# Head of a Mamba-2 layer kernel: x laid out by partition, squares on two engines, the first token half taken through dt by itself

**Trace summary.** The page is one execution under the profiler, slowest core; times in us unless marked ns, Lnnn a source line. Parts: engine busy times, 40 slices in busy tenths (PEclk is TensorE's granted clock), DMA queues, the critical chain, the costliest instruction groups (busy, mean ns, idle before and its releaser), DMA issues.

```text
span 790.3 us, 12123 instructions; the slowest of 8 cores (785.3 to 790.4 us)
## 1 busy us (share of the span) xinstructions
PE 760.4 (96%) x4366; PEld 645.3 (82%) x4382; DVE 537.3 (68%) x769; ACT 476.8 (60%) x726; POOL 456.3 (58%) x331
## 2 busy tenths in 40 slices
PE   5999999999999999999999999999999999996896
PEld 5777888888888888888888888888888888785784
DVE  2798766676766877586847776686757776578533
ACT  4867567574848466565748565666658474746440
POOL 4543857585746666584838666484748565557300
PEclk9999999999999999999999999999999999999899
DMA  6402033223242114023232214213222323015920
GB/s 169 157 18 74 23 84 103 72 81 94 52 124 81 57 38 148 27 80 94 81 94 81 67 34 141 52 55 94 86 89 80 84 58 113 27 35 152 304 97 13
DMA packets 35002, 67.52 MB, mean 85 GB/s; under 512 B 5096, under 2 KB 5480, under 8 KB 34944
## 3 DMA queue, kind: packets, MB, share of 16 engines
q1 hardware_dynamic: 34944, 66.76, 28.6%
HBM read 66.38 MB, written 0.36 MB: 84 GB/s over the span
## 4 chain that ended last, share of the span: by engine, by line
PE 82%; DVE 7%; issue 6%; ACT 2%; DMA 2%; SPq 1%; POOL 0%; POOLq 0%; DVEq 0%; ACTq 0%
PE proj L1218 47%; PE misc L1218 15%; PE turn L1330 7%; PE misc L1360 4%; DVE conv L958 2%; PE misc L1382 2%; PE misc L1384 2%; PE misc L1383 2%; PE misc L1367 2%; DMA w_raw<-in_w 2%; DVE mix L1055 1%; PE misc L1373 1%; PE misc L1307 1%; PE misc L1351 1%; DVE e_t L948 0%
## 5 line engine op out<-in xcount | busy, mean ns | idle before, releaser
L958 DVE SCALAR_TENSOR_TENSOR conv<-proj,par,conv 128x1023 f32<-128x1023 f32 (+2 forms) x216 | 276.6, 1281 | 137.0 <-ACT conv L714 131.8
L1218 PE MATMUL proj<-h_hi,w_hi 128*128 128x512 f32 x584 | 243.0, 416 | 1.8 <-DVE h_lo L934 1.4
L1218 PE MATMUL proj<-h_hi,w_lo 128*128 128x512 f32 x584 | 230.7, 395 | 0.0
L1218 PE MATMUL proj<-h_lo,w_hi 128*128 128x512 f32 x584 | 230.6, 395 | 0.0
L541 POOL TENSOR_TENSOR w_lo<-w_raw,w_hi 128x512 fp32r<-128x512 f32 x72 | 94.6, 1314 | 215.6 <-ACT w_hi L665 215.5
L714 ACT ACTIVATE conv<-proj,par 128x1024 f32<-128x1024 f32 x72 | 86.9, 1206 | 108.0 <-PE proj L1218 108.0
L570 POOL TENSOR_TENSOR hs_lo<-hs_f,hs_hi 128x896 fp32r<-128x896 f32 x63 | 134.9, 2141 | 9.3 <-ACT hs_hi L748 8.6
L1218 PEld LDWEIGHTS proj<-h_hi,w_hi 128*128 128x128 f32 x584 | 109.7, 188 | 28.8 <-issue 4.2
L1218 PEld LDWEIGHTS proj<-h_hi,w_lo 128*128 128x128 f32 x584 | 109.6, 188 | 26.5
L1218 PEld LDWEIGHTS proj<-h_lo,w_hi 128*128 128x128 f32 x584 | 109.9, 188 | 25.0 <-issue 3.4
L720 ACT ACTIVATE conv<-conv 128x1024 f32<-128x1024 f32 x72 | 76.3, 1060 | 68.0 <-DVE conv L958 67.3
(11 more groups left out here) (181 smaller groups left out, 1138.3 us busy)
## 6 DMA issues: line engine op xcount, KB each, us to landing
w_raw<-in_w SPq DMA_DIRECT2D x72, 256.0 KB, 4.6
g_raw<-in_w SPq DMA_DIRECT2D x64, 256.0 KB, 4.2
wo_raw<-out_w SPq DMA_DIRECT2D x60, 256.0 KB, 2.8
f_raw<-w_ffn SPq DMA_DIRECT2D x11, 768.0 KB, 12.6
xs<-x SPq DMA_DIRECT2D x4, 512.0 KB, 7.9
w_c<-in_w SPq DMA_DIRECT2D x8, 256.0 KB, 4.5
w_raw<-out_w SPq DMA_DIRECT2D x4, 256.0 KB, 6.2
mix<-in_w SPq DMA_DIRECT2D x1, 256.0 KB, 10.8
```

The costliest lines, as they stand in the source:

```text
L958: nc.vector.scalar_tensor_tensor(dst[:, back:], src[:, 0:TOKENS - back], tap_col(g, ct, TAPS - 1 - back), dst[:, back:], ALU.mult, ALU.add)\
L1218: ins = nc.tensor.matmul(out_ap, lhs[a](i), rhs[b](i), start=j == 0, stop=j == len(products) - 1)
```

**Timings so far.**

| what | before |
|---|---|
| time, median of the runs | 791.46 us |
| fastest run | 790.88 us |
| span of the profiled execution (slowest core) | 790.3 us |
| spans of the 8 cores in it | 785.3 to 790.4 us |
| TensorE busy | 760.4 us, 96% |
| VectorE, ScalarE, GpSimd busy | 537.3, 476.8, 456.3 us |
| TensorE busy in 0 to 20.5 us, 34.3 to 60 us | 15.87, 24.02 us |
| TensorE busy in 120 to 700 us | 580.00 of 580 us |
| granted TensorE clock in 8 to 12, 12 to 16, 16 to 20, 20 to 24 us | 0.84, 0.50, 0.81, 1.00 |
| DMA share and rate in 0 to 20.5 us | 0.82, 233 GB/s |

**Task.**

```python
h = x * rsqrt(mean(x * x, axis=-1) + EPS) * norm_w
proj = einsum('bsd,od->bso', h, in_proj_w)          # gate 8192, hidden 8192, B 1024, C 1024, dt 128
gate, hBC, dt = proj[..., :8192], proj[..., 8192:18432], proj[..., 18432:]
hBC = silu(causal_conv(hBC, conv_w, conv_b))        # 4 taps
dt = softplus(dt + dt_bias)
A = -exp(A_log)
# scan over tokens in chunks of 128 with decays exp(cumsum(A * dt)), inputs hidden * dt
# y = scan + D * hidden, then y * silu(gate), RMS norm per group, out_proj, residual
x = layernorm(x + block(x))
x = layernorm(x + ffn(x))                           # int weights, silu(gate) * up, down
```

**Patch.**

- The host lays x out by partition, [128, 8, 512], so that a pair of chunks is 4 KB in one piece for each partition in place of two of 2 KB.
- The queue of SyncE loads the dt weight between the second and the third x pair. The four small loads (norm_w, dt_bias, A_log, D) go out on ScalarE's queue instead, ahead of its squares.
- ScalarE squares the even chunks, VectorE the odd ones.
- ScalarE copies (rounds) the dt weight right behind its squares; weight tile 0 is copied at the half, weight tile 1 after it.
- TensorE turns half 0, runs its products with ones, takes half 0 through the dt projection, turns half 1, and goes on to project(0, 0). The dt projection of half 1 follows behind that. VectorE normalizes half 1 after the last h_lo of half 0.

```diff
...
@@ -395,14 +396,10 @@
 
         @block.sync
         def _(sp):
-            x_v = x.rearrange("(c p) d -> p c d", p=P)
             for i in range(4):
-                sp.dma_start(xs[:, 2 * i:2 * i + 2, :], x_v[:, 2 * i:2 * i + 2, :]).then_inc(x_loaded[i], 16)
-            sp.dma_start(norm_w_cols, norm_w).then_inc(small_loaded, 16)
-            sp.dma_start(dt_bias_col, dt_bias).then_inc(small_loaded, 16)
-            sp.dma_start(a_row[:, :], a_log.partition_broadcast(P)).then_inc(small_loaded, 16)
-            sp.dma_start(d_row[:, :], d_heads.partition_broadcast(P)).then_inc(small_loaded, 16)
-            sp.dma_start(dtw_raw, in_w[DT_ROW, :, :]).then_inc(dtw_loaded, 16)
+                if i == 2:
+                    sp.dma_start(dtw_raw, in_w[DT_ROW, :, :]).then_inc(dtw_loaded, 16)
+                sp.dma_start(xs[:, 2 * i:2 * i + 2, :], x[:, 2 * i:2 * i + 2, :]).then_inc(x_loaded[i], 16)
 
             def load_tile(n):
                 g = n // GROUP_TILES
@@ -647,12 +644,16 @@
         @block.scalar
         def _(act):
 
-            for c in range(CHUNKS):
-                act.wait_ge(x_loaded[c // 2], 16)
-                nc.scalar.activation(u_t[:, c % 2 * 512:c % 2 * 512 + 512], xs[:, c, :], ACT.Square,
-                                     accum_out=sum_sq[:, c:c + 1]).then_inc(xsq_ready, 1)
-                if c:
-                    act.wait_ge(xsq_ready, c)
+            act.dma_start(norm_w_cols, norm_w).then_inc(small_loaded, 16)
+            act.dma_start(dt_bias_col, dt_bias).then_inc(small_loaded, 16)
+            act.dma_start(a_row[:, :], a_log.partition_broadcast(P)).then_inc(small_loaded, 16)
+            act.dma_start(d_row[:, :], d_heads.partition_broadcast(P)).then_inc(small_loaded, 16)
+            for i in range(CHUNKS // 2):
+                act.wait_ge(x_loaded[i], 16)
+                if i >= 2:
+                    act.wait_ge(xsq_act, i - 1)
+                nc.scalar.activation(u_t[:, i % 2 * HALF:i % 2 * HALF + HALF], xs[:, 2 * i, :], ACT.Square,
+                                     accum_out=sum_sq[:, 2 * i:2 * i + 1]).then_inc(xsq_act, 1)
             act.wait_ge(small_loaded, 64)
 
             def split_hi(n):
@@ -667,13 +668,12 @@
 
             act.wait_ge(dtw_loaded, 16)
             nc.scalar.activation(flat(w_hi[:, dtw_slot, :, :]), dtw_raw, ACT.Copy).then_inc(dtw_hi, 1)
-            split_hi(0)
 
 
             for j in range(2 * K_TILES):
                 hf, t = j // K_TILES, j % K_TILES
                 if j == K_TILES:
-                    split_hi(1)
+                    split_hi(0)
                 act.wait_ge(xT_done, j + 1)
                 if hf:
                     nc.scalar.activation(h_own[:, t, :], x_bank[j % 4][:, HALF - C_COLS:], ACT.Copy,
@@ -682,8 +682,8 @@
                                      scale=norm_w_cols[:, t:t + 1]).then_inc(hhi_ready, 1)
 
 
+            split_hi(1)
             nc.scalar.activation(a_row[:, :], a_row[:, :], ACT.Exp).then_inc(sp_act, 1)
-            act.wait_ge(xsq_ready, CHUNKS)
             for hf in range(2):
                 part = slice(hf * HALF, (hf + 1) * HALF)
                 act.wait_ge(dt_done, hf + 1)
@@ -908,8 +908,17 @@
 
         @block.vector
         def _(dve):
+            def odd_squares(hf):
+                for i in range(2 * hf, 2 * hf + 2):
+                    dve.wait_ge(x_loaded[i], 16)
+                    if i >= 2:
+                        dve.wait_ge(xsq_dve, i - 1)
+                    nc.vector.scalar_tensor_tensor(ln_t[:, i % 2 * HALF:i % 2 * HALF + HALF], xs[:, 2 * i + 1, :], 1.0, xs[:, 2 * i + 1, :],
+                                                   ALU.mult, ALU.mult, accum_out=sum_sq[:, 2 * i + 1:2 * i + 2]).then_inc(xsq_dve, 1)
+
             def mean_squares(hf):
-                dve.wait_ge(xsq_ready, 4 * hf + 4)
+                dve.wait_ge(xsq_act, 2 * hf + 2)
+                dve.wait_ge(xsq_dve, 2 * hf + 2)
                 part = sum_sq[:, 4 * hf:4 * hf + 4]
                 nc.vector.tensor_scalar(part, part, 1.0 / D_MODEL, EPS, ALU.mult, ALU.add).then_inc(xms_ready, 1)
 
@@ -918,16 +927,17 @@
                 for c in range(4 * hf, 4 * hf + 4):
                     nc.vector.tensor_scalar(xs[:, c, :], xs[:, c, :], rstd_x[:, c:c + 1], None, ALU.mult).then_inc(xn_ready, 1)
 
+            odd_squares(0)
             mean_squares(0)
             norm_tokens(0)
-
+            odd_squares(1)
+            mean_squares(1)
             dve.wait_ge(x_loaded[3], 16)
             nc.vector.tensor_scalar(acc[:, :], xs[:, PRE, :], 2.0, None, ALU.mult).then_inc(acc_started, 1)
-            mean_squares(1)
             for j in range(2 * K_TILES):
                 hf, t = j // K_TILES, j % K_TILES
                 part = slice(hf * HALF, (hf + 1) * HALF)
-                if j == 0:
+                if j == K_TILES:
                     dve.wait_ge(acc_started, 1)
                     norm_tokens(1)
                 dve.wait_ge(hhi_ready, j + 1)
@@ -1227,25 +1237,28 @@
             keep_clock(IDLE_START)
             pe.wait_ge(consts_ready, 1)
 
-            for j in range(2 * K_TILES):
-                hf, t = j // K_TILES, j % K_TILES
-                if j == K_TILES:
-                    keep_clock(IDLE_HALF)
-                for c in range(4):
-                    if t == 0:
-                        pe.wait_ge(xn_ready, 4 * hf + c + 1)
-                    if j >= 4 and c == 0:
-                        pe.wait_ge(hlo_ready, j - 3)
-                    ins = nc.tensor.transpose(x_bank[j % 4][:, c * P:c * P + P], xs[:, 4 * hf + c, t * P:t * P + P], ident[:, :])
-                ins.then_inc(xT_done, 1)
-
-
-            pe.wait_ge(dtw_lo, 1)
-            for hf in range(2):
+            def turn_tokens(hf):
+                for t in range(K_TILES):
+                    j = K_TILES * hf + t
+                    for c in range(4):
+                        if t == 0:
+                            pe.wait_ge(xn_ready, 4 * hf + c + 1)
+                        if hf and c == 0:
+                            pe.wait_ge(hlo_ready, j - 3)
+                        ins = nc.tensor.transpose(x_bank[j % 4][:, c * P:c * P + P], xs[:, 4 * hf + c, t * P:t * P + P], ident[:, :])
+                    ins.then_inc(xT_done, 1)
+
+            def project_dt(hf):
                 tok = slice(hf * HALF, (hf + 1) * HALF)
                 pe.wait_ge(hlo_ready, K_TILES * (hf + 1))
                 three_passes(proj[1][:, tok], [lambda t: w_hi[:, dtw_slot, t, :], lambda t: w_lo[:, dtw_slot, t, :]],
+
+            turn_tokens(0)
+            keep_clock(IDLE_HALF)
+            pe.wait_ge(dtw_lo, 1)
+            project_dt(0)
+            turn_tokens(1)
@@ -1406,6 +1419,8 @@
 
             for k in range(N_TILES):
                 project(k, 0)
+                if k == 0:
+                    project_dt(1)
                 if k == 2:
                     turn_steps()
                 if k == 3:
@@ -1503,7 +1518,8 @@
         here = (core + 1) * P
         empty = TOKENS - here
         in_maps.append({
-            "x": np.concatenate([np.zeros((empty, D_MODEL), tokens.dtype), tokens[:here]]),
+            "x": np.ascontiguousarray(np.concatenate([np.zeros((empty, D_MODEL), tokens.dtype), tokens[:here]])
+                                      .reshape(CHUNKS, P, D_MODEL).transpose(1, 0, 2)),
             "valid": np.concatenate([np.zeros(empty // P, np.float32), np.ones(here // P, np.float32)]),
             **shared})
```

More of the change, by code:

```diff
@@ L267, in build @@
         copies_ready = sem("copies_ready")
-        xsq_ready = sem("xsq_ready")
+        xsq_act = sem("xsq_act")
+        xsq_dve = sem("xsq_dve")
         xms_ready = sem("xms_ready")
```

**Outcome.** The edit cost 0.76% of the run time.

| what | before | after |
|---|---|---|
| time, median of 12 executions each | 792.73 us | 799.48 us |
| fastest execution | 790.88 us | 795.16 us |
| ratio, after to before | | 1.0076, 95% interval 1.0052 to 1.0100 |
| spans of the 8 cores in the profiled execution | 785.3 to 790.4 us | 788.4 to 798.8 us |
| mean of those eight spans | 788.5 us | 792.8 us |

A forecast was written before the change was run, and what follows sets the result against it. The prediction took VectorE's softplus chain in the head to set the pace, with TensorE's 1.5 us gain lost in waits. The chain's 1.6 us delay gave 791.5 + 1.6 = 793.1 us, between 790.0 and 795.5.

The forecast's parts named there:

- What counts: VectorE sets the pace at TensorE's waits at 47.08 and 58.68 us; TensorE's 1.5 us gain becomes waits, end moves 1.6 us.
- Where the second dt half stands: In the head, dt of the second half was to run from 26.6 to 29.7 us, where before it ended at 28.1.
- The start of the first dt product: In the head, split squares and the earlier dt weight were to end the first half's splitting at about 18 us.
- The length of that product: The first half's twelve dt products on TensorE were to take 3.07 us, to 21.2 us.
- The third term: Behind the first dt product, the second turn was to run to about 23.5 us and project(0, 0) until 26.6.
- The clock: TensorE idles before dt during the weights' wait; a later restoration of its clock could add 1 us or more.
- The way to the other side: x lands 1.5 us earlier in 4 KB rows, VectorE's e_t work takes 1.5 us less; the kernel takes 790.1 us.

**Why the prediction was wrong.**

The main cause of the measured outcome is the new order of work. The second half of the tokens is turned only behind the first half's dt product, so that its splitting by ScalarE and VectorE no longer runs beside that product, and project(0, 0) too goes ahead of the second dt half. The second dt half, on which softplus and the convolution of the first tiles hang, is done at 32.0 us in place of 28.3 (means of 8 cores). With this order alone on the kernel before, the spans of cores 0 to 5 rose from 788.0 to 792.0 us on average; with the whole change they are 791.7. (Cores 6 and 7 are left out, since on the chip of these runs their clock was low in most executions of the kernel before.)

- **What counts, right.** The prediction said that VectorE sets the pace up to 59 us, that TensorE's own gain turns into waits, and that the end moves with the softplus chain. The trace bears this out: TensorE waits 1.85 us for the first convolution at 43.39 us, and the turn of tile 1 stands 33.0 to 33.3 us behind the start of the second dt half on every core, where it stood 33.6 before.
- **Where the second dt half stands, the step that failed.** The prediction let the first half's dt product run from 18 to 21.2 us and the second dt half start at 26.6, 1.6 us later than before. It started at 29.18 us on the slowest core and at 28.9 on average, 3.7 us later than before on average. Two terms of the sum were too small:
  - The start of the first dt product. It was at 19.83 us in place of 18. On this core x pair 3 landed only at 15.1 us, and ScalarE takes the dt weight behind the squares of that pair. The small loads on ScalarE's queue delay pair 3, but putting them back helps little: the first half was then split at 19.3 us on average for 19.6, since ScalarE waited for the small loads instead.
  - The length of that product. It took 4.57 us in place of 3.1 (4.3 on average), most of it at the lower clock of 1.2 GHz.

  The third term, from the end of that product to the start of the second dt half, was not too small: 5.4 us forecast, 4.8 measured (24.40 to 29.18). But the prediction filled it with project(0, 0) alone and left out the splitting of half 1, which is what is waited for last. That splitting runs from its first copy at 24.87 us to the end of its last h_lo at 29.14, while project(0, 0) ends at 28.95. By these rows (an estimate, no run takes the two apart) putting the second dt half ahead of project(0, 0) would gain nothing, and turning half 1 ahead of the first dt product, as before, would let the second dt half start at about 27.4, 1.8 us earlier.
- **The clock, named but left out of the sum.** The prediction said that the idle time before dt could cost 1 us or more. In 16 to 20 us the slowest core has TensorE busy for 0.17 us, and the granted clock of the next four is 0.57, most of it at 1.2 GHz. Six cores idled 3.9 to 5.1 us there and took 4.4 to 5.3 us for the product, two idled 1.4 and 2.3 us and took 3.0. So the cost differs from core to core, and the time is the slowest core's. With 21 products with ones in place of 7 before it, the product took 3.2 us but started 0.9 us later, and cores 0 to 5 took 791.7 us as with the change: this filling gained nothing.
- **The way to the other side, wrong.** x in 4 KB pieces was to land 1.5 us earlier. With the layout alone nothing moved (0.9994 of before, 0.9980 to 1.0007). VectorE's e_t did get shorter, 3.13 us for 3.85, but the wait behind it grew from 0.17 to 0.90 us.
- **What was not thought of: a second cause behind the first.** Moving four small loads (some 130 KB in all) to ScalarE's queue, ahead of its squares, cost the kernel before 4.7 us by itself: pair 3 took 10.6 to 13.3 us to land in place of 8.4 to 9.8, and in the old order of work its normalization stands ahead of the first h_lo. In the new order it stands behind the last h_lo of half 0 and is hidden. So the two do not add (4.1 and 4.7 us alone, 3.7 together with the rest), and undoing one uncovers the other: with the order put back 791.7 us, with the small loads put back 791.0 for 787.4. With the order and the dt weight's load both put back, and the small loads still on ScalarE's queue, the loss was 1.5 us and not 4.7. So something else in the change, the squares on two engines or the later copies of the weight tiles, gives some 3 us back in the old order; no run shows which. No run had the old order with the old queue and all the rest of the change; what it would take is not shown.
- **The time itself.** By the ratio the time rose by 6.0 us, more than the head's 3.7. Part is that the slowest core counts and the cores became more unequal: the seven executions of after in which every core kept its clock took 795.16 to 799.87 us, 797.5 on average, where the eight of before took 790.88 to 793.7 us, 792.1 on average. The rest is a pair of cores with a low clock, in 5 of 12 executions. In the profiled one it is low in the feed-forward layer and costs some 7 us; where it lies in the other four is not known. It is not shown to be the change's.

**What to carry to other kernels.**

When a product is put ahead of other work on one engine, ask which engines worked beside it: here the first dt product ran while the second half was split, and 3 us of matmuls put in front of that half's turn came out as 4 us at the end. Find the row from which the rest follows at a fixed distance (here the second dt half) and price the change there, once for each chain that leads to it. A load that landed 3 us later cost 4.7 us in one order and nothing that could be measured in the other. And when a change with several parts loses, undo its parts in pairs too, as one cause can hide the next.

**What the runs showed of the hardware.**

- **Small loads beside large ones slow them.** Four loads of 2 KB, 0.5 KB and twice 64 KB on ScalarE's queue, issued beside x, made the last of four 512 KB loads land 10.6 to 13.3 us after its issue; with the small loads behind x on SyncE's queue it was 8.4 to 9.8. Whether the second queue or only the earlier issue does it, no run takes apart. The Trainium skill, "DMA: Bandwidth & Descriptors", section "Issuing engines are not separate DMA queues", says that loads from both issuing engines interleave on the same 16 DMA engines; the later landing is in line with it.
- **VectorE beside GpSimd.** Four multiplications of 128x512 took 1.67 us alone, 3.60 and 4.60 us when GpSimd's splits ran beside them, one of the four growing to 1.48 us. The Trainium skill, "SBUF — State Buffer", section "Who interferes with whom", has the two share a pair of ports under an exclusive lock for such instructions; the trace agrees with an engine that waits for a whole GpSimd instruction (1.26 to 1.48 us each), though it does not show the lock.
- **A third clock, by pairs of cores.** Beside 0.5 and 1.0 the clock of cores 2 and 3 of after is 0.81 for 44 us at the end (751 to 795 us), in the feed-forward layer. From 120 to 700 us, with TensorE busy for 580 of 580 us, it was 1.00. On another chip cores 6 and 7 had 0.82 from 36 to 50 us and 0.98 on average from 30 to 700 us, and core 6 had 1.00 in the feed-forward layer (755 to 797 us). The Trainium skill, "TensorE: Matmul & The Clock Gate", section "Seeing it yourself", names 13/16 of 2.4 GHz as a current limit for a whole die under dense matmuls. The figure agrees; here pairs of cores had it and their neighbours on the die did not.
